# Token tiles of the top-2 expert layer's end summed, normalised and stored among the slot tiles

**Trace summary.** One profiled execution on the slowest core, in us unless ns is written; L12 is line 12 of the kernel. 1 busy time (PEld: TensorE's weight loads), 2 busy tenths in 40 slices (PEclk: granted clock), 3 DMA queues, 4 the chain that ended last, 5 costly groups with the idle time before them and its releaser, 6 DMA issues.

```text
span 633.5 us, 9085 instructions; the slowest of 8 cores (621.8 to 633.5 us)
## 1 busy us (share of the span) xinstructions
PE 476.5 (75%) x3164; PEld 225.9 (36%) x3164; DVE 368.5 (58%) x781; ACT 326.6 (52%) x467; POOL 278.3 (44%) x273
## 2 busy tenths in 40 slices
PE   0559978887999999998888781499999999960000
PEld 0335543332444444344333341255555555530000
DVE  8527865646799979999566466421111111107885
ACT  0004218886788878887898442012222222224786
POOL 8000205566676767676667610222222222108870
PEclk9979969998999999999999895599999999995555
DMA  8999711672655739173471498534444444317996
GB/s 121 154 180 159 139 67 22 113 131 35 133 83 151 102 99 170 50 117 114 91 210 51 162 332 301 189 124 137 139 133 138 138 136 129 108 66 203 295 303 258
DMA packets 38562, 91.61 MB, mean 145 GB/s; under 512 B 3424, under 2 KB 13028, under 8 KB 38136
## 3 DMA queue, kind: packets, MB, share of 16 engines
q0 software_dynamic: 17840, 44.87, 37.4%
q1 hardware_dynamic: 20680, 46.17, 21.5%
HBM read 94.45 MB, written 35.39 MB: 205 GB/s over the span
## 4 chain that ended last, share of the span: by engine, by line
PE 40%; DVE 30%; ACT 12%; DMA 9%; POOL 5%; issue 4%; POOLq 0%
PE mp L906 21%; DMA XB<-xfm 5%; DVE AT L1250 5%; ACT ES L927 5%; DVE RS L1117 3%; PE pv L665 3%; DVE QP L1119 3%; DVE QP L1114 3%; PE mp_t L889 3%; PE wb L632 3%; DMA YC<-ys,RI 2%; POOL YA L596 2%; ACT LR L938 2%; DVE RS L1113 2%; DVE XP L1258 2%
## 5 line engine op out<-in xcount | busy, mean ns | idle before, releaser
L560 POOL TENSOR_TENSOR ES<-ES,CB 128x256 bf16<-128x256 bf16 (+1 forms) x160 | 145.6, 924 | 157.4 <-ACT ES L927 98.1
L927 ACT ACTIVATE ES<-sp 128x1024 bf16<-128x1024 f32 (+2 forms) x160 | 143.5, 957 | 34.6 <-PE sp L651 34.6
L906 PE MATMUL mp<-EW,XGT 128*128 x624 | 141.8, 381 | 0.1
L1025 ACT CAST YB<-mp 128x1024 bf16<-128x1024 f32 x39 | 39.5, 1014 | 138.9 <-PE mp L906 138.9
L1450 DVE COPY XGT<-mp_t 128x1024 bf16<-128x1024 bf16 x39 | 27.0, 692 | 128.5 <-PE mp_t L889 128.5
L580 POOL DMA_INDIRECT XG<-x1s,RI x39 | 37.0, 949 | 140.7 <-PE mp_t L889 102.3
L665 PE MATMUL pv<-ES,VB 128*128 128x512 bf16 (+2 forms) x448 | 85.8, 309 | 14.4 <-DVE AT L1250 14.4
L906 PEld LDWEIGHTS mp<-EW,XGT 128*128 128x128 bf16 x624 | 59.7, 98 | 65.7 <-issue 1.6
L632 PE MATMUL wb<-XB,WQ 128*128 128x512 bf16 x256 | 59.7, 380 | 6.1 <-DVE XT L1293 2.4
L1250 DVE TENSOR_TENSOR AT<-pv,LR 64x512 bf16<-64x512 f32 x64 | 43.8, 685 | 31.9 <-ACT LR L941 30.8
L651 PE MATMUL sp<-QP,KB 64*128 64x512 bf16 (+2 forms) x448 | 54.6, 311 | 1.3 <-ACT ES L927 1.3
(11 more groups left out here) (180 smaller groups left out, 616.5 us busy)
## 6 DMA issues: line engine op xcount, KB each, us to landing
ewb<-ewt POOLq DMA_DIRECT2D x6, 2048.0 KB, 18.0
EW<-ewb SPq DMA_DIRECT2D x6, 2048.0 KB, 15.0
ys<-YB SPq DMA_DIRECT2D x39, 256.0 KB, 2.1
XR<-xstd SPq DMA_DIRECT2D x16, 512.0 KB, 4.4
out<-SC SPq DMA_DIRECT2D x16, 512.0 KB, 6.1
XB<-xfm POOLq DMA_DIRECT2D x4, 1024.0 KB, 37.7
x1s<-AT SPq DMA_DIRECT2D x16, 256.0 KB, 6.4
EW<-ewt POOLq DMA_DIRECT2D x2, 2048.0 KB, 17.8
```

The costliest lines, as they stand in the source:

```text
L560: e.tensor_tensor(v, v, m, ALU.mult).then_inc(s_mask, 1)
L906: i = e.matmul(mp[a % 2][:, 512 * half:512 * (half + 1)], XGT[a % 2][:, 128 * ci:128 * (ci + 1)], EW[:, DynSlice(v + (1024 * ci + 512 * ha ...
L927: e.activation(dst, src, AF.Exp).then_inc(s_sr[n % 2], 1)
L1025: e.copy(YB[a % 2][:], mp[a % 2][:]).then_inc(s_yr, 1)
```

**Old kernel.**

| quantity | value |
|---|---|
| time, median of 3 runs | 637.65 us (635.01 to 648.23) |
| profiled execution: its own time | 635.3 us |
| profiled execution: span of the slowest core | 633.5 us (cores 621.8 to 633.5) |
| PE busy | 476.5 us (75%) |
| DVE busy | 368.5 us (58%) |
| ACT busy | 326.6 us (52%) |
| POOL busy | 278.3 us (44%) |
| DMA | 91.61 MB, mean 145 GB/s |
| mean granted TensorE clock, slowest core | 0.903 |
| expert matmuls (L906) | 624, busy 141.8 us |

**Task.**

```python
x = _layernorm(x + attention(x))           # 16 heads of 64, 4 key/value heads, window of 256
logits = x @ gate_w.T                      # 2048 tokens x 8 experts
w, sel = top_k(logits, 2); w = softmax(w)
out = sum over the two chosen experts e of w_e * (x @ expert_w[e].T)
x = _layernorm(x + out)
```

**Patch.** The slots are laid out in two halves. The first 23 slot tiles (NSA) come first and hold the choices of the first eight token tiles (TA); what room is left in an expert's tiles of this half is filled with choices of the later token tiles. The other 16 slot tiles follow, again expert after expert. The number of slot tiles stays 39. The table of the experts has 16 groups instead of 8 and is now computed behind the list of rows. Among the last 16 slot tiles the sums of token tiles 0 to 6 stand in VectorE's program, with their squares, deviations and normalising in ScalarE's, and their output stores are issued by ScalarE. GpSimd gathers their rows between the row gathers. The buffers of these tiles are other ones: the gathered rows go into parts of AT whose token tile is done and into parts of older tiles. Token tiles 8 to 15 get a pair of row buffers and a float32 buffer each, so that none of their gathers waits for a buffer. Squares go to PSUM, and the normalised tile is written over the sum.

```diff
+TA = 8
+NSA = 2 * TA + 7
+SUM_AT = {3: 0, 5: 1, 7: 2, 9: 3, 11: 4, 13: 5, 15: 6}
+LAST_BESIDE = max(SUM_AT[j - 4] + 2 for j in range(NS - NSA) if j - 4 in SUM_AT)
...
-    Y1 = [place(f"YA{i}", [128, 1024], BF16, E0 + 4096 * i) for i in range(4)]
-    Y2 = [place(f"YC{i}", [128, 1024], BF16, E0 + 4096 * i + 2048) for i in range(4)]
-    ZP = [place(f"ZP{i}", [128, 1024], F32, E0 + SLAB + 4096 * i) for i in range(3)]
-    SQ2 = place("SQ2", [128, 1024], BF16, E0 + SLAB + 12288)
-    SC = place("SC", [128, 4096], F32, E0 + 2 * SLAB)
+    YG = [place(f"YG{i}", [128, 1024], BF16, E0 + 2048 * i) for i in range(2 * (NT - TA))]
+    ZB = [place(f"ZB{i}", [128, 1024], F32, E0 + 2 * SLAB + 4096 * i) for i in range(NT - TA)]
...
-    XG = [place(f"XG{i}", [128, 1024], BF16, WO0 + 2048 * i) for i in range(4)]
...
+    XG = [place(f"XG{i}", [128, 1024], BF16, EGM0 + 2048 * i) for i in range(4)]
+    ZA = [place(f"ZA{i}", [128, 1024], F32, at) for i, at in enumerate((WO0, WO0 + 4096, LR0))]
+    YP = [place(f"YP{i}", [128, 1024], BF16, at) for i, at in enumerate((VGZ0, VGZ0 + 2048, RT0, RT0 + 2048))]
...
+    def first_rows(t):
+        if t >= TA:
+            return YG[2 * (t - TA)][:]
+        return AT[:, 1024 * (t - 2):1024 * (t - 1)] if t >= 2 else YP[2 * t][:]
+    def second_rows(t):
+        if t >= TA:
+            return YG[2 * (t - TA) + 1][:]
+        return YP[2 * (t % 2)][:] if t >= 2 else YP[2 * t + 1][:]
+    def sums_of(t):
+        return ZB[t - TA][:] if t >= TA else ZA[t % 3][:]
...
         for a in range(NS):
             e.wait_ge(s_yr, a + 1)
             e.dma_start(y_d[128 * a:128 * (a + 1), :], YB[a % 2][:]).then_inc(s_yd[a % 2], 16)
-        for t in range(NT):
+        for t in range(TA, NT):
             e.wait_ge(s_o, t + 1)
-            e.dma_start(out_d[128 * t:128 * (t + 1), :],
-                        SC[:, 1024 * (t % 4):1024 * (t % 4 + 1)]).then_inc(s_out[t % 4], 16)
-        for i in range(4):
-            e.wait_ge(s_out[i], 64)
+            e.dma_start(out_d[128 * t:128 * (t + 1), :], sums_of(t)).then_inc(s_outb, 16)
+        for i in range(3):
+            e.wait_ge(s_out[i], 16 * len(range(i, TA, 3)))
+        e.wait_ge(s_outb, 16 * (NT - TA))
...
+        def gather_results(t):
+            for n, dst in ((0, first_rows(t)), (1, second_rows(t))):
+                col = R_SI + 16 * n + t
+                e.indirect_dma_start(dst, None, y_d[0:128 * (NS if t >= TA else NSA), :],
+                                     IndirectOffsetOnAxis(ap=RI[:, col:col + 1], axis=0)).then_inc(s_yg[t], 16)
         e.wait_ge(s_x1d, 256)
+        e.wait_ge(s_pv, NSTEP)
         e.wait_ge(s_idx, 1)
         for a in range(NS):
             gather_rows(a)
+            j = a - NSA
+            if j == 5:
+                e.wait_ge(s_yd[0], 16 * ((NSA + 1) // 2))
+                e.wait_ge(s_yd[1], 16 * (NSA // 2))
+                e.wait_ge(s_eid, 1)
+                gather_results(0)
+                gather_results(1)
+            if j - 4 in SUM_AT:
+                t = SUM_AT[j - 4] + 2
+                e.wait_ge(s_z, t - 1)
+                gather_results(t)
+        for t in range(LAST_BESIDE + 1, TA):
+            e.wait_ge(s_z, t - 1)
+            gather_results(t)
         e.wait_ge(s_y, NS)
-        e.wait_ge(s_yd[0], 16 * (NS // 2 + 1))
+        e.wait_ge(s_yd[0], 16 * ((NS + 1) // 2))
         e.wait_ge(s_yd[1], 16 * (NS // 2))
-        for t in range(NT):
-            if t >= 4:
-                e.wait_ge(s_z, t - 3)
-            for k, dst in ((0, Y1[t % 4]), (1, Y2[t % 4])):
-                col = R_SI + 16 * k + t
-                e.indirect_dma_start(dst[:], None, y_d[:, :],
-                                     IndirectOffsetOnAxis(ap=RI[:, col:col + 1], axis=0)
-                                     ).then_inc(s_yg[t % 4], 16)
+        for t in range(TA, NT):
+            gather_results(t)
...
-        e.matmul(rk[:, 0:136], CB[:, B_UPPER:B_UPPER + 128], MM[:, 0:136], start=True, stop=False)
+        e.matmul(rk[:, 0:144], CB[:, B_UPPER:B_UPPER + 128], MM[:, 0:144], start=True, stop=False)
         for t in range(NT):
-            n = 16 - t
+            n = 16 - t + (1 if t < TA else 0)
             i = e.matmul(rk[:, 8 * (t + 1):8 * (t + 1 + n)], CB[:, B_ONES:B_ONES + 128],
                          bc(MM[:, 8 * t:8 * t + 1], [[0, n], [1, 8]]), start=False, stop=(t == NT - 1))
         i.then_inc(s_rk, 1)
...
-        for a in range(NS):
+        def results(a):
             e.wait_ge(s_y, a + 1)
             if a >= 2:
                 e.wait_ge(s_yd[a % 2], 16 * (a // 2))
             e.copy(YB[a % 2][:], mp[a % 2][:]).then_inc(s_yr, 1)
         def squares2(t):
             e.wait_ge(s_z, t + 1)
-            e.activation(SQ2[:], ZP[t % 3][:], AF.Square,
+            e.activation(sq_p[:], sums_of(t), AF.Square,
                          accum_out=RF[:, R_ST + 8 * (t % 3) + 2:R_ST + 8 * (t % 3) + 3]).then_inc(s_z2, 1)
         def normalise2(t):
             st = R_ST + 8 * (t % 3)
             e.wait_ge(s_st, t + 1)
-            if t >= 4:
-                e.wait_ge(s_out[t % 4], 16 * (t // 4))
-            e.activation(SC[:, 1024 * (t % 4):1024 * (t % 4 + 1)], ZP[t % 3][:], AF.Identity,
+            e.activation(sums_of(t), sums_of(t), AF.Identity,
                          bias=RF[:, st + 6:st + 7], scale=RF[:, st + 7:st + 8]).then_inc(s_o, 1)
-        squares2(0)
-        for t in range(1, NT):
-            rstd(RF, R_ST + 8 * ((t - 1) % 3), NT + t)
+        def out_rows(t):
+            e.wait_ge(s_o, t + 1)
+            e.dma_start(out_d[128 * t:128 * (t + 1), :], sums_of(t)).then_inc(s_out[t % 3], 16)
+        def rstd2(t):
+            rstd(RF, R_ST + 8 * (t % 3), NT + t + 1)
+        for a in range(NS):
+            t = SUM_AT.get(a - NSA)
+            before = SUM_AT.get(a - NSA - 1, 0)
+            if t is not None and t > 0:
+                rstd2(t - 1)
+            results(a)
+            if t is not None:
+                squares2(t)
+                if t > 0:
+                    normalise2(t - 1)
+            elif before > 0:
+                out_rows(before - 1)
+        last = max(SUM_AT.values())
+        out_rows(last - 1)
+        for t in range(last + 1, NT):
+            rstd2(t - 1)
             squares2(t)
             normalise2(t - 1)
-        rstd(RF, R_ST + 8 * ((NT - 1) % 3), 2 * NT)
+            if t - 1 < TA:
+                out_rows(t - 1)
+        rstd2(NT - 1)
         normalise2(NT - 1)
...
-        step(e.tensor_copy(RF[:, R_TOT:R_TOT + 8], rk[:, 128:136]))
-        e.wait_ge(s_v, cv.n)
-        step(e.tensor_tensor(RF[:, R_GT:R_GT + 128].rearrange("p (a b) -> p a b", b=16),
-                             bc(RF[:, R_TOT:R_TOT + 1], [[1, 8], [0, 16]]),
-                             bc(CF[:, C_J128:C_J128 + 1], [[0, 8], [1, 16]]), ALU.is_gt))
-        e.wait_ge(s_v, cv.n)
-        step(e.reduce_sum(RF[:, R_NT:R_NT + 8], RF[:, R_GT:R_GT + 128].rearrange("p (a b) -> p a b", b=16), axis=AX))
-        e.wait_ge(s_v, cv.n)
-        step(e.tensor_scalar(RF[:, R_NT:R_NT + 8], RF[:, R_NT:R_NT + 8], 1.0, 128.0, ALU.max, ALU.mult))
-        e.wait_ge(s_v, cv.n)
-        step(e.tensor_tensor(RF[:, R_LTM:R_LTM + 64].rearrange("p (a b) -> p a b", b=8),
-                             bc(RF[:, R_NT:R_NT + 1], [[0, 8], [1, 8]]),
-                             CF[:, C_LT:C_LT + 64].rearrange("p (a b) -> p a b", b=8), ALU.mult))
-        e.wait_ge(s_v, cv.n)
-        step(e.reduce_sum(RF[:, R_BASE:R_BASE + 8], RF[:, R_LTM:R_LTM + 64].rearrange("p (a b) -> p a b", b=8),
+        step(e.tensor_copy(RF[:, R_TOT:R_TOT + 16], rk[:, 128:144]))
+        e.wait_ge(s_v, cv.n)
+        step(e.tensor_tensor(RF[:, R_GT:R_GT + 256].rearrange("p (a b) -> p a b", b=16),
+                             bc(RF[:, R_TOT:R_TOT + 1], [[1, 16], [0, 16]]),
+                             bc(CF[:, C_J128:C_J128 + 1], [[0, 16], [1, 16]]), ALU.is_gt))
+        e.wait_ge(s_v, cv.n)
+        step(e.reduce_sum(RF[:, R_NT:R_NT + 16], RF[:, R_GT:R_GT + 256].rearrange("p (a b) -> p a b", b=16), axis=AX))
+        e.wait_ge(s_v, cv.n)
+        step(e.tensor_scalar(RF[:, R_NT:R_NT + 16], RF[:, R_NT:R_NT + 16], 1.0, 128.0, ALU.max, ALU.mult))
+        e.wait_ge(s_v, cv.n)
+        step(e.tensor_copy(RF[:, R_AB:R_AB + 8], RF[:, R_NT + 8:R_NT + 16]))
+        step(e.tensor_tensor(RF[:, R_AB + 8:R_AB + 16], RF[:, R_NT:R_NT + 8], RF[:, R_NT + 8:R_NT + 16], ALU.subtract))
+        e.wait_ge(s_v, cv.n)
+        for half in range(2):
+            step(e.tensor_tensor(RF[:, R_LTM + 64 * half:R_LTM + 64 * (half + 1)].rearrange("p (a b) -> p a b", b=8),
+                                 bc(RF[:, R_AB + 8 * half:R_AB + 8 * half + 1], [[0, 8], [1, 8]]),
+                                 CF[:, C_LT:C_LT + 64].rearrange("p (a b) -> p a b", b=8), ALU.mult))
+        step(e.reduce_sum(RF[:, R_SA:R_SA + 1], RF[:, R_AB:R_AB + 8], axis=AX))
+        e.wait_ge(s_v, cv.n)
```

(129 more changed lines are left out.)

**Effect.** Run time went down by 2.8%.

| quantity | before | after |
|---|---|---|
| time, median | 636.75 us (5 runs, 635.01 to 648.23) | 618.95 us (5 runs, 614.91 to 666.98) |
| ratio, 95% interval | | 0.9723 (0.9689 to 0.9757) |
| span of the slowest core, profiled execution | 633.5 us (core 7) | 617.2 us (core 3), its own time 618.95 us |
| spans of the cores | 621.8 to 633.5 us | 605.4 to 617.2 us |
| DMA | 91.61 MB | 91.61 MB |

The change is 2.8% faster, which is -17.6 us by the ratio, where -24 us were forecast. The windows that answer to the earlier trace rows are these, of the slowest core after (core 3), columns as there. The second is a stretch of the tail.

What follows compares the result with a forecast made beforehand. The tail was taken as bound by VectorE and DMA alike, so the count of tiles left at the end decides; -26 + 0.8 + 1 = -24 us from about 635 gave 611 us, range 603 to 622.

Steps and rivals of the forecast that it cites:

- 8 x 3.3 = 26 us: Tail after the last expert matmul: eight token tiles leave VectorE's chain, about 3.3 us each, -26 us.
- The index: Serial path ahead of the slot stage: added operations about +2 us, expert table moved behind about -1.2 us, together +0.8 us.
- the last term of the sum: Last sixteen slot steps: small stalls of TensorE, +1 us.
- 255 GB/s beside a tail of 335 GB/s: Slot steps with token tiles: DMA traffic about 255 GB/s where the tail reaches 335, each engine keeping slack.
- The danger that the prediction named: Last sixteen slot steps: delayed row gathers or column copies, 2.4 us or more each, ending at 650 us; slower given 0.03.

**Why the prediction was right in direction and too large by a third.**

The main cause of the gain is that eight of the sixteen token tiles left the tail. It was forecast at 8 x 3.3 = 26 us, and the stretch from the last expert matmul to the end fell from 69.4 to 43.6 us on the median core, 25.8 us. The pace of the tail is nearly the same (on core 7, from the first sum of the first tile to that of the last: 49.2 us for 15 intervals before, 22.3 us for 7 after, so 3.28 and 3.19 us). The new buffers, and gathers that wait for nothing, hence gave little; the count of tiles did it. With the new slot order and index put into the kernel before, and all sums at the end as before, the time was 637.42 us, ratio 1.002: the order enables the gain and is none of it.

The index was forecast at +0.8 us: ten more small VectorE operations, less the experts' table that moved behind the list of rows. From the choices to the first row gather the median core took 17.5 us instead of 16.6, +0.9 us. This step held. From there to the first transpose it took 7.8 us instead of 6.9, for which the forecast had no term and the runs show no cause.

The step that failed is the last term of the sum, 1 us for small stalls of TensorE in the last sixteen slot steps. The stage grew by 5.8 us on the median core (154.7 to 160.5 us), 10.7 on core 7 and 8.9 on core 6, and nearly all of it in these last steps. Behind the term stood the argument that 255 GB/s beside a tail of 335 GB/s leaves slack. That counted bytes. The DMA engines were held by time, not bytes: on core 7 they were busy 0.91 of four microseconds and moved 64 GB/s. The holders are the gathers of wholly empty slot tiles, all of whose 128 rows are row 0 of x1; their 4 KB packets took 0.69 to 1.02 us on core 7, where most others took 0.2 to 0.3. Behind them, waits for the store of a result took 14.70 and 10.09 us instead of 2.01, so ScalarE found neither of its two buffers free; and gathered rows came late as well. TensorE stood still for both: on core 7 4.5 us for ScalarE's copies and 2.8 us for rows, in the mean over the cores 2.2 and 1.4 us, and 1.5 and 2.0 us in a second execution.

With the empty slots reading 128 different rows, and nothing else changed but two small operations, these stalls went: from slot tile 20 to slot tile 37 seven cores took the 66.3 us of the kernel before and one 68.1, where the unchanged kernel took 68.6 to 76.3. On the same chip the time fell from 619.0 to 612.05 us (medians of the runs in the ratios; ratios 0.9777 and 0.9651, intervals apart). The same spread in the kernel before changed nothing (ratio 1.0005). That 612.05 us is near the forecast 611 is in part luck: the term of 1 us was meant for the last steps, which lost nothing there on most cores, while the stage still took 1.0 us more than before (155.7 against 154.7 us) in its first steps, unexplained.

The danger that the prediction named was late row gathers, or sums that hold VectorE's column copies, at 2.4 us or more in each of the last sixteen steps. Late rows did come, on seven of eight cores, but in one or two steps each and not in all. The longest stall of this kind in the first execution was on core 3, the slowest: its chain waits 9.62 us for a row gather behind a token tile's gathers, and TensorE stood still for 2.9 us. Core 3's own two empty slot tiles were gathered only afterwards; the awaited gather had packets of 0.50 us, though it fetched rows for a full slot tile, and one of the token tile's gathers in front of it 0.62 us. With the rows spread on all cores this stall went as well (one execution each of two timings), but by what way repeated rows slow other gathers, perhaps those of other cores, is not shown. The path that the prediction hadn't named, the store of results, cost about as much as the one that it had.

Leaving out the output stores of token tiles 0 to 4 gave 616.65 us (ratio 0.9698, its interval overlaps that of the kernel after), and the cores with four empty slot tiles still took 161.3 and 159.8 us for the stage. TensorE's gaps for ScalarE's copies shrank to 0.2 us in the mean (from 2.2), those for gathered rows stayed at 1.2. The stall takes two things together, the repeated rows and the token tiles' traffic beside them: with the new order alone packets took up to 1.05 us and TensorE had no gap, and with all the traffic but spread rows it had one gap of 1.6 us, on one core.

The Trainium skill, page "DMA: Bandwidth & Descriptors", section "Issuing engines are not separate DMA queues", says that transfers issued by different engines run on the same 16 DMA engines and interleave. The trace agrees: gathers from GpSimd's queue delayed stores from SyncE's. The same page, section "Queues, rings and completion order", says that a DMA engine takes turns between the queues that have work, a packet each. By that alone a store would be slowed but never stand still. In core 7's trace between 534.6 and 543.8 us, with a result store issued at 534.57, the queues moved this much (packets, MB, share of 16 engines):

```profile
q0 software_dynamic: 166, 0.57, 78.5%
q10 hardware_dynamic: 16, 0.07, 1.7%
```

SyncE's queue is absent, ScalarE's (an output store issued at 533.55) got 16 packets. Why the result store got no turn in 9.2 us is not settled. That it stood behind the output store, which itself got few turns, fits the run without the early output stores, where TensorE hardly waited for ScalarE's copies any more. It can't be all of it, though: with the new order alone, where ScalarE issues no stores, a result store issued at 545.4 us on core 6 landed after 6.4 us, and from 545.5 to 548.5 us the software queue had all of the 41 packets.

Also open: why packets of a repeated row took 0.18 to 0.60 us in the kernel before and up to 1.05 us with the new order. The order alone is enough for it, without any added traffic. (All these are means over the 64 packets of one gather.)

**What to carry to other kernels.**

Work moved from a tail into a stage with idle engines was worth its count times the tail's pace here (8 tiles of 3.3 us, 25.8 us measured), and that part could be read from the profile before. Whether the stage has room on the DMA engines must be read from the busy share beside the GB/s, and for the packets that are slowest, not from GB/s alone. Give padding indices of a gather different rows: the gathers of one repeated row cost nothing in the kernel before, and 7 us of the time once the token tiles' transfers needed the same DMA engines.

**What the runs showed of the hardware.**

In the kernel after, a gather of 128 x 2 KB in which every row is the same held the DMA engines for 3.8 to 4.9 us on core 7 (from the start of its first packet to that of its last), in packets of 0.69 to 1.02 us; the same gathers over 128 rows took 1.8 to 2.8 us in packets of 0.18 to 0.25 us. The slowness depends on circumstances that weren't isolated: in the kernel before such gathers ran in packets of 0.18 to 0.60 us.

A 256 KB store that took 2.01 us in the kernel before was waited for for up to 14.7 us with such gathers in front, though in the first 9.2 us of that wait the DMA engines moved only 71 GB/s. The granted clock of TensorE was 0.81 and 0.76 on average in the window of core 7's first stall and in the next one, after 1.00 before it, so part of each ran at the lower of its two levels, 1.2 GHz. TensorE was idle for 2.6 of the first window's four microseconds. The restart is slow: on core 3's chain the sixteen matmuls after the stall took 5.24 us instead of 3.45, with a granted clock of 0.57 on average from 546 to 550 us:

```profile
545.50 0.62 PE mp_t L943 x8
546.12 0.27 issue
546.38 5.24 PE mp L960 x16
551.62 0.45 PE mp_t L943 x8
552.07 3.45 PE mp L960 x16
```
